# Loads ordered by need, four placing transfers per query tile, and a regrouped last weight tile in a two-layer attention kernel

## The edit

In the opening the loads are issued in another order and in other pieces: each row tile of block 0 has its own load, `wq` is laid out by query tile on the host, its first tile is sent with the key and value weights, block 1 comes with the rest of `wq`, and blocks 2 and 3 after the second placing. Query tiles 0, 1 and 2 are made ahead of the steps, tile 3 in the first; only tiles 0 and 1 are placed ahead of the steps. The first query product stands ahead of the key and value product. The bias rows and their wait move into the steps. The DRAM buffer is laid out by part, with the 16 dimensions outermost within a part (`wq` has its columns in that order), so that one transfer fills two slots, 32 partitions with one run of memory each: four transfers for a tile. At the end TensorE does the last tile's second up product after the first two row tiles of the down products, and four of the last sums are VectorE's where three were.

```diff
 LOW = 4 * 1024
-LAST_SUMS = NT - 3
+LAST_SUMS = NT - 4
 def alibi_slopes(n):
...
         rows = dram["x"].rearrange("(n p) d -> p n d", p=P)
-        sp.dma_start(X[:, 0:BT, :], rows[:, 0:BT, :]).then_inc(x_in[0], 16)
-        sp.dma_start(wkv_raw[:, :, :], dram["wkv0"]).then_inc(kv_in, 16)
-        sp.dma_start(wq_raw[:, :, :], tiled("wq0")).then_inc(wq_in, 16)
-        for b in range(1, NB):
-            sp.dma_start(X[:, b * BT:(b + 1) * BT, :], rows[:, b * BT:(b + 1) * BT, :]).then_inc(x_in[1], 16)
+        for t in range(BT):
+            sp.dma_start(xrow(0, t), rows[:, t, :]).then_inc(x_in[t], 16)
+        sp.dma_start(wkv_raw[:, :, :], dram["wkv0"]).then_inc(kv_q0_in, 16)
+        sp.dma_start(wq_raw[:, 0, :, :], dram["wq0"][0]).then_inc(kv_q0_in, 16)
+        sp.dma_start(wq_raw[:, 1:JT, :, :], dram["wq0"][1:JT].rearrange("j p k n -> p j k n")).then_inc(q_x1_in, 16)
+        sp.dma_start(X[:, BT:2 * BT, :], rows[:, BT:2 * BT, :]).then_inc(q_x1_in, 16)
         sp.dma_start(wf_raw[:, :, :], tiled("wf0")).then_inc(wf_in, 16)
...
         sp.dma_start(bf_raw[:, :, :], tiled("bf0")).then_inc(wf_in, 16)
+        send_q(sp, 0, 0)
+        place_q(sp, 0, 0)
         sp.dma_start(wo_raw[:, :, :], tiled("wo0")).then_inc(wo_in, 16)
-        for j in range(JT):
-            send_q(sp, 0, j)
-            place_q(sp, 0, j)
+        send_q(sp, 0, 1)
+        place_q(sp, 0, 1)
+        for b in range(2, NB):
+            sp.dma_start(X[:, b * BT:(b + 1) * BT, :], rows[:, b * BT:(b + 1) * BT, :]).then_inc(x_in[2], 16)
         for i in range(END):
...
                 place_q(sp, b + 1, 1)
-            if 1 <= b < NB and s == 1:
+            if within(b) and s == 1:
                 send_q(sp, b, 2)
-            if 1 <= b < NB and s == 2:
+            if within(b) and s == 2:
                 send_q(sp, b, 3)
                 place_q(sp, b, 2)
-            if 1 <= b < NB and s == 5:
+            if within(b) and s == 5:
                 place_q(sp, b, 3)
...
         if b:
-            sp.wait_ge(q_in[j], 16 * len(Q_PARTS) * b)
-        sp.dma_start(bounce[j], q_stage[j % 2][:, :, :]).then_inc(q_sent[j % 2], 16)
+            sp.wait_ge(q_in[j], 64 * b)
+        sp.dma_start(bounce[j].rearrange("s p q -> p s q"), q_stage[j % 2][:, :, :]).then_inc(q_sent[j % 2], 16)
     def place_q(sp, b, j):
...
             sp.wait_ge(st_b, PAIRS * (b - 1) + PPJ * (j + 1))
-        parts = bounce[j].rearrange("(h d) s q -> s d h q", d=HD0)
-        for slot, part in enumerate(Q_PARTS):
-            sp.dma_start(q_aug[slot * HD0:(slot + 1) * HD0, 8 * j:8 * j + 8, :], parts[part]).then_inc(q_in[j], 16)
+        rows = bounce[j].rearrange("s (d h) q -> (s d) (h q)", d=HD0)
+        heads = slice(8 * j, 8 * j + 8)
+        for slot in range(0, 6, 2):
+            sp.dma_start(q_aug[slot * HD0:(slot + 2) * HD0, heads, :], rows[0:2 * HD0, :]).then_inc(q_in[j], 16)
+        sp.dma_start(q_aug[6 * HD0:ROWS, heads, :], rows[2 * HD0:3 * HD0, :]).then_inc(q_in[j], 16)
     def place_max(sp, g):
...
             ln1.inverse(pl, t, minus_half)
-        for j in range(JT):
-            pool_q_lo(pl, 0, j)
-        pool_v(pl, 0)
+        pool_q_lo(pl, 0, 0)
         for t in range(BT):
             ln1.inverse(pl, BT + t, minus_half)
+        pool_q_lo(pl, 0, 1)
+        pool_v(pl, 0)
         for i in range(END):
...
         sync_consts(act)
-        act.wait_ge(kv_in, 16)
+        act.wait_ge(kv_q0_in, 32)
         act.activation(wkv[0][:, :, :], wkv_raw[:, :, :], ACT.Copy).then_inc(w_hi, 1)
-        act.wait_ge(wq_in, 16)
-        for j in range(JT):
-            act.activation(wq[0][:, :, j * P:(j + 1) * P], wq_raw[:, :, j * P:(j + 1) * P], ACT.Copy).then_inc(w_hi, 1)
+        act_wq(act, 0)
         for t in range(BT):
             act_xT(act, 0, t, t)
+        act_wq(act, 1)
+        act_q(act, 0, 0)
+        act_wq(act, 2)
+        act_q_mid(act, 0, 0)
+        act_wq(act, 3)
         act_kv(act, 0, 2)
         act_k_mid(act, 0)
-        for j in range(JT):
-            act_q(act, 0, j)
-            act_q_mid(act, 0, j)
+        act_q(act, 0, 1)
+        act_q_mid(act, 0, 1)
         act.wait_ge(small_in, 144)
...
         act.activation(bias_hi[:, :], bias_raw[:, :], ACT.Copy).then_inc(rows_made, 1)
+        act_q(act, 0, 2)
         for i in range(END):
             act_step(act, i)
+
+    def act_wq(act, j):
+        if j:
+            act.wait_ge(q_x1_in, 32)
+        act.activation(wq[0][:, j, :, :], wq_raw[:, j, :, :], ACT.Copy).then_inc(w_hi, 1)
     def act_xT(act, b, t, bank):
...
     def vector(dve):
-        dve.wait_ge(x_in[0], 16)
         for t in range(BT):
+            dve.wait_ge(x_in[t], 16)
             ln1.stats(dve, t, xrow(0, t))
             ln1.moments(dve, t)
+        ln1.apply(dve, 0, xrow(0, 0), x_tok[:, 0, :])
         lo_part(dve, wkv[0][:, :, :], wkv[1][:, :, :], wkv_raw[:, :, :], w_hi, 1, qkv_lo)
-        for t in range(BT):
-            ln1.apply(dve, t, xrow(0, t), x_tok[:, t, :])
+        ln1.apply(dve, 1, xrow(0, 1), x_tok[:, 1, :])
         dve_wq(dve, 0)
...
             dve_xT(dve, 0, t, t)
-        for j in range(1, JT):
-            dve_wq(dve, j)
+        dve_wq(dve, 1)
+        dve.wait_ge(q_x1_in, 32)
+        ln1.stats(dve, BT, xrow(1, 0))
+        ln1.moments(dve, BT)
+        dve_q(dve, 0, 0)
+        dve_wq(dve, 2)
+        dve_wq(dve, 3)
         dve_k(dve, 0, 2)
+        ln1.stats(dve, BT + 1, xrow(1, 1))
         dve_k_lo(dve, 0)
+        ln1.moments(dve, BT + 1)
+        dve_q(dve, 0, 1)
         dve_v(dve, 0)
-        for j in range(JT):
-            dve_q(dve, 0, j)
+        for t in range(BT):
+            dve_a1(dve, 1, t)
         dve.wait_ge(small_in, 144)
+        dve_q(dve, 0, 2)
+        for i in range(END):
+            dve_step(dve, i)
+
+    def dve_wq(dve, j):
+        lo_part(dve, wq[0][:, j, :, :], wq[1][:, j, :, :], wq_raw[:, j, :, :], w_hi, 1 + j + 1, qkv_lo)
+
+    def dve_bias(dve):
         dve.wait_ge(rows_made, 2)
...
                                  ALU.mult, ALU.add).then_inc(masks_made, 1)
-        dve.wait_ge(x_in[1], 16 * (NB - 1))
-        for t in range(BT):
-            ln1.stats(dve, BT + t, xrow(1, t))
-            ln1.moments(dve, BT + t)
-        for t in range(BT):
-            dve_a1(dve, 1, t)
-        for i in range(END):
-            dve_step(dve, i)
-
-    def dve_wq(dve, j):
-        cols = slice(j * P, (j + 1) * P)
-        lo_part(dve, wq[0][:, :, cols], wq[1][:, :, cols], wq_raw[:, :, cols], w_hi, 1 + j + 1, qkv_lo)
     def dve_a1(dve, b, t):
...
             dve_gates(dve)
+        if b == 0 and s == 1:
+            dve_bias(dve)
     def dve_stats(dve, b, s):
...
             t = (s - 3) // 4
+            if b == 0 and t == 0:
+                dve.wait_ge(x_in[2], 16 * (NB - 2))
             ln1.stats(dve, (b + 2) * BT + t, xrow(b + 2, t))
...
             pe_xT(pe, 0, t, t)
+        pe.wait_ge(xT_lo, BT)
+        pe_q(pe, 0, 0)
         pe.wait_ge(qkv_lo, 1)
         pe_kv(pe, 0, 2)
-        pe_q(pe, 0, 0)
+        pe_q(pe, 0, 1)
         pe_v(pe, 0)
-        for j in range(1, JT):
-            pe_q(pe, 0, j)
+        pe_q(pe, 0, 2)
+        pe_q(pe, 0, 3)
         pe.wait_ge(small_in, 144)
-        pe.wait_ge(masks_made, 1)
         pe.wait_ge(ones_made, 2)
...
             pe.wait_ge(x1T_lo, b * BT + t + 1)
+            if b == 0 and t == 0:
+                pe.wait_ge(masks_made, 1)
             pe.matmul(ps[6 + t][:, :], ones[:, :], bias_hl[:, :], start=True, stop=False)
...
         def step(f, n):
-            for c in range(C):
-                gate_up(pe, f, n, c)
-            if not ends(f):
+            if ends(f):
+                ending(pe, f, n)
+            else:
+                for c in range(C):
+                    gate_up(pe, f, n, c)
                 down(pe, (f - 1,), f - 1, 1 - n)
+        def ending(pe, f, n):
+
+            pair = lambda rows: down(pe, (f - 1, f), f - 1, 1 - n, rows)
+            gate_up(pe, f, n, 0)
+            gate_up(pe, f, n, 1, (0,))
+            pair(range(0, 2))
+            gate_up(pe, f, n, 1, (1,))
+            pair(range(2, NT))
+
         over_tiles(pe, step)
-        down(pe, (FT - 2, FT - 1), FT - 2, (FT - 2) % 2)
     def gate(act, f, c):
...
         def step(f, n):
-            for c in range(C):
-                gate(act, f, c)
-            for c in range(C):
-                high(act, f, n, c)
+            gate(act, f, 0)
+            if ends(f):
+                high(act, f, n, 0)
+            gate(act, f, 1)
+            if not ends(f):
+                high(act, f, n, 0)
+            high(act, f, n, 1)
         over_tiles(act, step)
...
         def step(f, n):
-            for c in range(C):
-                gated(dve, f, c)
-            if not ends(f):
-                add(f - 1)
-
-        def add(f):
-            for t in range(NT):
+            gated(dve, f, 0)
+            if ends(f):
+                add(f - 1, range(0, 2))
+            gated(dve, f, 1)
```

(45 more changed lines are left out.)

## The computation

```python
x = x + layernorm(alibi_attention(layernorm(x)))      # layer 0: 32 heads of 16, one key head, causal
x = x + layernorm(xn @ W.T + bias + adapters(xn))     # 16 adapters of rank 16; xn = layernorm(x)
x = x + layernorm(gqa_rope_attention(layernorm(x)))   # layer 1: 32 query heads of 128, 8 key heads
xt = layernorm(x)
x = x + layernorm((silu(xt @ Wg.T) * (xt @ Wu.T)) @ Wd.T)   # F = 1376
```

## Baseline

| | before |
|---|---|
| time, median of 3 (us) | 1170.37 (1169.94 to 1173.51) |
| profiled execution, its own time / span (us) | 1167.12 / 1165.3 |
| granted TensorE clock, mean | 0.969 |
| PE busy (us, share) | 1066.3, 92% |
| DVE busy | 715.8, 61% |
| ACT busy | 644.0, 55% |
| POOL busy | 643.3, 55% |
| PE busy in 0 to 32.5 us | 11.35 us |
| PE busy in 32.5 to 49.0 us | 9.54 us, clock 0.72 |
| PE busy in 1139.5 to 1151.0 us | 10.69 us |
| PE busy in 1151.0 to 1165.3 us | 0.00 us |

### Its profile

One profiled execution on the slowest core, in us unless ns is written; L12 is line 12 of the kernel. 1 busy time (PEld: TensorE's weight loads), 2 busy tenths in 40 slices (PEclk: granted clock), 3 DMA queues, 4 the chain that ended last, 5 costly groups with the idle time before them and its releaser, 6 DMA issues. The chain is left out here.

```text
span 1165.3 us, 23051 instructions
## 1 busy us (share of the span) xinstructions
PE 1066.3 (92%) x7400; PEld 928.3 (80%) x7400; DVE 715.8 (61%) x2245; ACT 644.0 (55%) x1504; POOL 643.3 (55%) x775
## 2 busy tenths in 40 slices
PE   3578897878889999999999999999999998999994
PEld 3356675658779999999999999999999876888883
DVE  3878787864566566665666666565665764444345
ACT  3478777755566666656666575666666554111112
POOL 1589888874456444535544454563455664544435
PEclk9799999969999999999999999999999998999998
DMA  7212222110101011001101010110110001111101
GB/s 261 63 62 77 70 67 61 55 52 4 35 4 55 2 37 55 36 0 54 36 0 54 36 47 7 36 54 0 36 54 2 1 1 55 55 33 49 54 1 73
DMA packets 37417, 50.39 MB, mean 43 GB/s; under 512 B 4947, under 2 KB 26337, under 8 KB 36451
## 3 DMA queue, kind: packets, MB, share of 16 engines
q1 hardware_dynamic: 36736, 49.27, 12.7%
q10 hardware_dynamic: 614, 0.29, 0.1%
HBM read 44.10 MB, written 5.24 MB: 42 GB/s over the span
## 5 line engine op out<-in xcount | busy, mean ns | idle before, releaser
L200 PE MATMUL bank<-XT_hi,w_hi 128*128 128x256 f32 x768 | 219.2, 285 | 0.0
L202 PE MATMUL bank<-XT_hi,w_lo 128*128 128x256 f32 x768 | 217.0, 283 | 0.0
L201 PE MATMUL bank<-XT_lo,w_hi 128*128 128x256 f32 x768 | 215.7, 281 | 0.0
L1720 ACT ACTIVATE prob<-prob,neg_max 128x128 f32<-128x128 f32 (+1 forms) x256 | 113.3, 445 | 59.8 <-DVE neg_max L1907 59.8
L200 PEld LDWEIGHTS bank<-XT_hi,w_hi 128*128 128x128 f32 x768 | 145.5, 189 | 0.0
L201 PEld LDWEIGHTS bank<-XT_lo,w_hi 128*128 128x128 f32 x768 | 145.1, 189 | 0.0
L202 PEld LDWEIGHTS bank<-XT_hi,w_lo 128*128 128x128 f32 x768 | 145.0, 189 | 0.0
L2100 POOL TENSOR_SCALAR prob<-prob,row_inv 128x128 f32<-128x128 f32 (+1 forms) x256 | 138.0, 559 | 1.0 <-DVE row_inv L1915 1.0
L2092 POOL TENSOR_TENSOR q_rot<-q_rot,sin 128x512 f32<-128x512 f32 x64 | 82.8, 1293 | 80.2 <-ACT q_rot L1687 80.2
L452 POOL TENSOR_TENSOR prob_lo<-prob,prob_hi 128x768 f16<-128x768 f32 x64 | 105.5, 1652 | 15.3 <-ACT prob_hi L601 15.3
L200 PE MATMUL bank<-wo_hi,oT_hi 128*128 128x512 f32 x256 | 106.5, 416 | 2.9 <-DVE q_sum L1883 2.2
(11 more groups left out here) (197 smaller groups left out, 3217.9 us busy)
## 6 DMA issues: line engine op xcount, KB each, us to landing
ffn_raw<-in_ffn_w_dram SPq DMA_DIRECT2D x11, 768.0 KB, 4.3
wo_raw<-in_wo_dram SPq DMA_DIRECT2D x8, 1024.0 KB, 4.8
q_aug<-q_bounce SPq DMA_DIRECT2D x112, 64.0 KB, 2.4
w_raw<-in_w_dram SPq DMA_DIRECT2D x7, 1024.0 KB, 5.8
w_raw<-in_w_dram SPq DMA_DIRECT2D x7, 512.0 KB, 4.0
q_bounce<-q_stage SPq DMA_DIRECT2D x16, 192.0 KB, 2.0
X<-in_x_dram SPq DMA_DIRECT2D x4, 512.0 KB, 9.4
out_dram<-X SPq DMA_DIRECT2D x8, 256.0 KB, 2.0
```

The lines of the kernel that those rows point to most:

```text
L200: pe.matmul(out, lh, rh, start=first, stop=False)
L201: pe.matmul(out, lh, rl, start=False, stop=False)
L202: return pe.matmul(out, ll, rh, start=False, stop=last)
L1720: act.activation(prob[:, h, c0:c1], prob[:, h, c0:c1], ACT.Exp, bias=neg_max[:, h, qb:qb + 1], scale=-1.0, accum_out=row_sum[:, h, qb:qb + ...
```

## Measured

New time over old: 0.9884, so faster.

| | before | after |
|---|---|---|
| time, median (us) | 1171.94 (1169.94 to 1174.74, 4 runs) | 1158.28 (1156.87 to 1160.57, 4 runs) |
| ratio to before, 95% interval | | 0.9884 (0.9854 to 0.9913) |
| profiled execution, own time / span | 1167.12 / 1165.3 | 1158.52 / 1156.7 |
| mean granted clock | 0.969 | 0.964 |

The median fell by 13.7 us (10.2 to 17.1 by the interval of the ratio), the profiled spans by only 8.6 us: the profiled execution of before was quicker than each of the four timed ones. So single traces are used here for waits and distances inside one execution, and the timed comparisons for sums. The "late product" is TensorE's first product of the second scores, which needs the placed maxima.

The account below looks back on a forecast made before the run. It took the opening to be bound by the first query tile, then VectorE's masks, and the end by VectorE's sums and statistics, then GpSimd's adds: 1170.4 - 11.5 - 4.5 = 1154.4 us, range 1148 to 1162.

Parts of the forecast that it names:

- The first query tile leaves at 17 us, first scores near 24: Opening: with its wq slice loaded first and its product ahead of the key product, tile leaves about 17 us, not 22.30.
- First mask near 25 us: Opening: VectorE's first mask, at 36.90 us before, starts near 25, as bias rows drop out and statistics fill earlier gaps.
- 10.4 us from first mask to late product: Opening: the stretch from 36.90 to 47.29 us before was taken to keep its length, being mostly VectorE work.
- the forecast's own 35.5: Opening: predicted time in us of TensorE's first product of the second scores, at 47.29 before.
- I count nothing for the smaller placing in later blocks: Blocks after the opening: shorter placing of query tiles was given no gain in the sum.
- 11.5 us for the opening: Opening: first product of the second scores comes 11.5 us sooner, and everything behind it in order shifts whole.
- 4.5 us for the end: End: last output leaves 4 us sooner, a little more from four stores queued behind GpSimd's add; 4.5 us taken.
- the same 1.79 us as before: End: VectorE's time per row tile, 14.3 us for eight, used to put its end near 1154, 0.8 us earlier.
- The other side, 1175 us: Opening and end: second tile queued behind wo and x loads, later maxima, GpSimd-slowed VectorE sums; 1175 us, slower 0.02.

## Afterwards

### Why the total came out right, and which steps did not

The forecast was 16 us, 11.5 in the opening and 4.5 at the end, down to 1154.4 us; the change gave 13.7 us (1171.94 to 1158.28, where the forecast had started from 1170.4, the median of three). **The main cause is the opening of the first layer, where loads and first products in the new order and four placing transfers per query tile instead of seven act together.** The new opening with the old end gave 11.2 us (ratio 0.9904). The new end (the last weight tile's products regrouped, four of the last sums on VectorE) with the old opening gave 2.6 us (0.9978). Neither half of the opening does it alone: four transfers in the old order gave 1.9 us (0.9984), and the whole change with seven transfers gave 3.0 us (0.9974), of which the end is 2.6.

Two things in a row limit the opening. The first is the start of VectorE's masks. With the old order they started at 36.5 to 36.9 us, after the bias rows and other statistics, however short the placing is; with the new order they start near 28.2 us. The second is SyncE's queue, which brings the query tiles and the row maxima of the first scores. "Late product" below is the first product of the second scores, which needs those maxima. It came at 47.3 to 47.8 us with the old order, at 43.8 with the new order and seven transfers, and at 40.9 to 42.7 in three traces with four. In one of these three it did not wait for the queue, in the others 0.9 and 1.7 us.

- **The first query tile leaves at 17 us, first scores near 24.** Right: 17.27 and 23.49 us. Smaller first loads and the query product ahead of the key product were both in the change; no run separates them.
- **First mask near 25 us.** Missed: 28.20. The load of `wo` was put on the same queue directly ahead of the second tile's write; the write took from 22.03 to 27.4 us, and ScalarE's next copy stood 5.59 us. With `wo` behind that write the copy came at 24.11 and the first mask at 24.87 us. That agrees with the Trainium skill, DMA: Bandwidth & Descriptors, section Queues, rings and completion order, by which each DMA engine consumes the descriptors of a ring in order.
- **10.4 us from first mask to late product, "mostly VectorE work that stays".** Missed: 12.7 us in the changed kernel. The work did not stay. VectorE's bias rows (0.73 us) were moved in between, its scaling of the adapters' matrix took 1.85 us instead of 0.88, and it waited 1.15 us instead of 0.57 for TensorE's adapter products, which ran at a granted clock of 0.52 instead of 0.76: 2.3 us together. The queue comes on top in other executions. With `wo` moved the distance was 14.3 us with a wait of 2.46 us for the maxima, whose transfers stood behind 1 MB of `x`, the writes of two query tiles and the placing of one. So the late product gained 6.4 us in the profiled pair, 4.6 to 6.9 over all traces, and not 11.5 (47.29 less the forecast's own 35.5 would even be 11.8).
- **"I count nothing for the smaller placing in later blocks."** This is the term that was left out. TensorE's waits for placed maxima from 40 to 240 us were 5.0 and 5.8 us in two traces of the old opening, 1.7 in the changed kernel, 2.0 with four transfers in the old order and 9.1 with seven in the new one, where two more tiles are placed within the steps. One tile's placing held the queue 3.1 to 3.2 us with seven transfers and, in the opening, 1.7 with four, and the maxima stand behind it.
- **11.5 us for the opening.** The size was right (11.2), and that was luck: 5 us too much before the late product and about 4 us left out behind it nearly cancel. What the traces show, some 6 us plus some 4, leaves about 1 us, less than the interval of the timed ratio (8.5 to 13.9 us). Layer 0's last reciprocal on VectorE says the same: 264.5 and 270.6 us with the old opening, 256.9, 257.8 and 260.1 with the new one, 9.3 us sooner on the mean. How much more order and transfers give together than the sum of both is known only as several us, and no closer. The two kernels with one half each also had a granted clock some 0.003 to 0.005 below that of before in their timed runs, which may have hidden some of what each half gives.
- **4.5 us for the end.** Right in direction, too large: 2.6 us timed (0.9 to 4.2), 3.2 us in the traces. The forecast had the last output leave 4 us sooner and a little more in its stores. The last sum ended only 1.1 us sooner, and the stores gave 2.1 us, as four of them had stood behind GpSimd's last sum. The step that failed is that each row tile would take VectorE the same 1.79 us as before: it waited 2.5 us for ScalarE's scaling, 1.81 of them at once. In GpSimd's program the first two tiles' inverse deviations stand behind the low part of the last half of `h`, so the first started at 1139.15 us where its input was complete at 1134.05, and VectorE's statistics may run only two tiles ahead of the scaling. With these inverses placed first the stretch from the last weight tile's first `h` product to the end fell from 28.6 to 26.8 us.
- **The other side, 1175 us.** The wait behind `wo` and the later `x` loads was named there, and it was real, but it only cut into the gain. VectorE's last sums were not slowed by GpSimd (0.63 to 0.69 us each); it was GpSimd that was slowed, by 0.93 us.

### What to carry to other kernels

Look for the next limit before you count a gain: here the compute order and the number of transfers measured 2 us or less alone and 11 together. With the old order the masks hid the shorter placing, and with seven transfers the later placings took back in waits what the new order had gained by the late product. A queue that carries both bulk loads and small transfers that a step waits for should be read as an engine with its own timeline: put the bulk behind the small ones, and count every issue in front of the one that is waited for. When work is brought forward on one engine, check every other engine's program order for something that now stands in front of its follow-up, and check what has been moved into the stretch that you count as unchanged.

### What the runs showed of the hardware

- **The clock's falls land elsewhere from run to run.** With the same instructions from 50 to 100 us the granted clock was 1.00 and 1.00 in one execution and 0.93 and 0.89 in another, that is, part of each stretch at 1.2 instead of 2.4 GHz, and the second was 4.9 us later at the last weight tile. In this kernel one pair of profiles cannot size a gain of 1%: it showed 8.6 us where the medians showed 13.7. The distances within the end stage, where the clock was 1.00 as long as TensorE worked, agreed better: 28.6 us in the changed kernel and in three further executions with the changed end, and 31.8, 31.8 and 31.2 us in three with the old one.
- **GpSimd is slower beside VectorE's last sums.** While VectorE made three sums of two SBUF operands (1150.70 to 1152.59 us), GpSimd's inverse took 0.92 us instead of 0.55 and its shift 0.83 instead of 0.27, together 0.93 us on the last row tile's chain. The Trainium skill, SBUF — State Buffer, section SBUF: two separate sides, says that a VectorE operation with two SBUF inputs and a GpSimd operation that reads SBUF take one shared port pair as an exclusive lock; as an estimate by that rule the shift waits for a sum of some 0.63 us, and the trace agrees, 0.56 us over its usual time.
- **In the placings the issue time did not go by the bytes.** SyncE was held 0.42 us for a placing transfer of 64 KB and 0.42 us for one of 128 KB, and a single maxima row of 2 KB held it 0.63 us in the middle of 96.
